# A two-layer language-model tower on one core: the second layer's q, k, v projections in rounded fp32 parts, and expert rows that are gated where they are made and added by the gathering DMA

## The chip, the cores and the metric

The kernel runs on one core of a Trainium2 chip. The metric is the device time of one execution in microseconds; lower is better. All times of this document are microseconds (us) unless marked ns. TensorE's two clock levels are 1.2 and 2.4 GHz; the profile gives the clock that was granted as a share of the upper one.

## The reference

4096 tokens (an array `x` of 32 x 128 token numbers below 2048) go through a token table and two layers. Cut to what matters:

```python
rec = gelu(codebook[index] @ W1 + b1) @ W2 + b2                    # 256 wide
h = rec + attn0(layernorm(rec))                                    # 16 heads of 16, softmax
# mixture of experts of layer 0: 8 routed experts, the 2 best of each token, and 2 shared ones
for e in range(8):
    y = y + gate_e[:, None] * ((silu(xt @ w1[e].T) * (xt @ w3[e].T)) @ w2[e].T)
h = h + y + shared(xt)
# attention of layer 1, with low-rank additions to the weights
qkv = x @ w_attn + b_attn + 2.0 * (x @ la @ lb)                    # x = layernorm(h)
k = fake_quant(k, kv_scale, kv_zero); v = fake_quant(v, kv_scale, kv_zero)   # clip, round
h = h + lora_linear(softmax(causal(q @ k.T / 4)) @ v, w_proj, ...)
h = h + bitlinear_ffn(layernorm(h))                                # inner width 1024
```

The work is done for 32 sequences of 128 tokens (`SEQ` = 32): a token's place in its sequence is the partition, and a causal mask holds within a sequence.

## The kernel before, in words

The five engines' instruction streams are written out by hand, with semaphores between them (`seen(engine, semaphore, i)` waits until item i is done). In order of time the stages are: a token table and a table of layer 0's q, k, v (to about 190 us), attention of layer 0 (to about 425), routing and the shared experts (to about 634), the 72 tiles of 128 routed rows (to about 861), attention of layer 1 (to about 1189), and the last feed-forward part.

Routing gives each token two places in a list of 72 x 128 rows, sorted by expert. GpSimd (`pool`) scatters the normalised rows `mxn` to the DRAM tensor `placed_x` at these places with 64 indirect DMAs (line 484), while the shared experts run. SyncE (`sp`) has filled `placed_x` with zeros before (line 335), and later loads it tile by tile into `ex` (two buffers, line 350). Each tile goes through its expert; VectorE (`dve`) copies the result from PSUM to `ey` (line 1562), and SyncE stores it to `placed_y`.

Attention of layer 1 works on one sequence per step, with a skew: in step s the engines work on the scores of sequence s, the transposed probabilities of s - 1, the output of s - 2 and s - 3, and ahead of that on the projections of s + 2. Each engine's order within a step is fixed:

- TensorE (`pe`): `scores(s)`, `on_turn(s-3)`, `x_turn(s+2)`, half of `p_turn(s-1)`, `o_turn(s-2)`, the other half, `project(s+2)`, `pv(s-1)`, `out_proj(s-3)`, `project_values(s+2)`.
- VectorE: `add(s-4)`, `values(s+1)`, `largest(s)` (row maxima of the scores), `clip(s+1)`, `shift(s)` (scores less maxima, which frees the score banks), `to_integer(s+1)`, `o_norm(s-2)`, `norm(s+3)`, moments of s + 4, and two `routed_add`s of s + 5.
- ScalarE (`act`): `o_copy`, `x_copy(s+2)`, four `p_copy`s, `q_copy(s+2)`, `exps(s)`, `raw_copy(s-1)`.
- GpSimd: `v_store(s)`, `gather_routed(s+6)` (two indirect DMAs from `placed_y` into `yrow`), `keys(s+1)`, `add_bias(s+3)`, `norm_scale(s+4)`.

`project` multiplies the transposed sequence `xT` with four blocks of 128 columns of the weights (two of q, two of k), each in two fp32 matmuls of 128 moving columns; `project_values` is two fp32 matmuls of 256 moving columns. Both write PSUM bank 6, through which `xT` passes too. `routed_add` multiplies a gathered row with its gate and adds it to the residual `resid`. The name `wqkv` in a row is the q, k, v weight, `banks` is PSUM.

Of the kernel before, what the change touches and what calls it, by code (L numbers as in the profile page):

```python
# [39 lines left out]
def build(nc, x_t, codebook_t, tok_w1, tok_b1, tok_w2, tok_b2,  # L40
# [27 lines left out]
    placed_x = nc.dram_tensor("placed_x", (NT * P, D), F32).ap()  # L68
    placed_y = nc.dram_tensor("placed_y", (NT * P, D), F32).ap()

    with ExitStack() as ctx:
# [34 lines left out]
        zeros = sb("zeros", [P, D])  # L106
# [35 lines left out]
        with ExitStack() as m_:  # L142
# [4 lines left out]
            mxn = sb("mxn", [P, SEQ, D], at=m_)  # L147
            mxT = sb("mxT", [P, 2, KD, GT], at=m_)
            with ExitStack() as a_:
# [11 lines left out]
                with ExitStack() as a1_:  # L161
                    stats = sb("stats", [P, 6], at=a1_)
                    mv = sb("mv", [P, 4, 2], at=a1_)
                    varp = sb("varp", [P, 2], at=a1_)
                    rstd = sb("rstd", [P, 2], at=a1_)
                    xn = sb("xn", [P, D], at=a1_)
                    xT = sb("xT", [P, KD, P], at=a1_)
                    kv = sb("kv", [P, 2, 2 * D], at=a1_)
                    V = sb("V", [P, 2, H, SLOT], at=a1_)
                    yrow = sb("yrow", [P, 2, TOP, D], at=a1_)  # L170
# [21 lines left out]
            with ExitStack() as e_:  # L192
                ex = sb("ex", [P, 2, D], at=e_)
# [6 lines left out]
                ey = sb("ey", [P, 2, D], at=e_)  # L200
        with ExitStack() as f_:
# [38 lines left out]
        names = ("stats aggr var rstd xn xT_psum xT qk_psum q k_read k v_psum v_read v chain s_psum rmax shifted prob pT_psum pT"  # L240
                 " o_psum oraw o2_psum rden onrm oT_psum oT y_psum resid biased").split()
        only_1 = "stats aggr var rstd xn xT_psum xT k_read v_psum v_read v chain biased".split()
        A = [{n: sem(f"a{i}_{n}") for n in names if i or n not in only_1} for i in range(2)]
        space_set = sem("space_set")
        M = {n: sem(f"m_{n}") for n in ("stats aggr var rstd xn xT_psum xT log_psum log route_psum route_exp route_max chain selected"
# [7 lines left out]
        y_gathered = [sem(f"y_gathered{b}") for b in range(2)]  # L253
        y_added, y_added_all = sem("y_added_first"), sem("y_added_both")
# [37 lines left out]
        def _(sp):  # L292
# [41 lines left out]
            for c in range(FILLS):  # L334
                sp.dma_start(placed_x[c * n * P:(c + 1) * n * P, :].rearrange("(n p) d -> p n d", p=P),
                             zeros[:].unsqueeze(1).broadcast_to([P, n, D])).then_inc(places_filled, 16)
# [10 lines left out]
            def tile_step(j, b):  # L347
                if has(j + 5, NT):
                    seen(sp, T["xT_psum"], j + 3, 1, 1, NT)
                    sp.dma_start(ex[:, 1 - b, :], tile_rows(placed_x, j + 5)).then_inc(tile_in[1 - b], 16)  # L350
# [13 lines left out]
        def _(pool):  # L364
# [52 lines left out]
            def attention(layer):  # L417
# [9 lines left out]
                def keys(s, b):  # L427
                    if has(s):
                        seen(pool, a["chain"], s, 2, 2)
                        seen(pool, a["s_psum"], s - 2)  # L430
                        k = kv[:, b, 0:D].rearrange("p (k n) -> p k n", k=KD)
# [4 lines left out]
                def v_store(s, b):  # L436
                    if has(s):
# [3 lines left out]
                        v = kv[:, b, D:2 * D].rearrange("p (h n) -> p h n", n=DH)  # L441
                        pool.tensor_scalar(V[:, b, :, 0:DH], v, minus_z[:, 0:1], kvs[:, 0:1], ALU.add, ALU.mult).then_inc(a["v"], 1)

                def gather_routed(s, b):
                    if has(s):
                        seen(pool, y_added_all, s - 2)
                        for c in range(TOP):
                            pool.indirect_dma_start(yrow[:, b, c, :], None, placed_y,  # L448
                                                    bass.IndirectOffsetOnAxis(ap=place[:, s, c:c + 1].bitcast(U32), axis=0))\
                                .then_inc(y_gathered[b], 16)  # L450
# [12 lines left out]
                def quant_step(s, b):  # L463
                    v_store(s, b)
                    gather_routed(s + 6, b)
                    keys(s + 1, 1 - b)
                    add_bias(s + 3)
                    norm_scale(s + 4, b)
# [6 lines left out]
                else:  # L475
                    skewed(pool, quant_step, SEQ, 6, 0)
# [5 lines left out]
            for s in range(SEQ):  # L482
                for c in range(TOP):
                    pool.indirect_dma_start(placed_x, bass.IndirectOffsetOnAxis(ap=place[:, s, c:c + 1].bitcast(U32), axis=0),  # L484
                                            mxn[:, s, :], None).then_inc(scattered, 16)
            for b in range(2):
                pool.wait_ge(tile_out[b], 16 * NT // 2)
# [47 lines left out]
        def _(pe):  # L535
# [117 lines left out]
            def attention(layer):  # L653
# [6 lines left out]
                else:  # L660
                    pe.wait_ge(T["y"], NT)

# [10 lines left out]
                def scores(s, b):  # L673
                    if has(s):
                        seen(pe, a["shifted"], s - 1)
                        seen(pe, a["k"], s)
                        seen(pe, a["q"], s)
# [22 lines left out]
                def x_turn(s):  # L700
                    if has(s):
                        seen(pe, a["xn"], s)
                        seen(pe, a["v_read"], s - 1)
# [27 lines left out]
                def project(s):  # L731
                    if has(s):
                        seen(pe, a["xT"], s)
                        for n in range(4):
                            for k in range(KD):
                                mm = pe.matmul(PS[:, 6, n * P:(n + 1) * P], wqkv[layer][:, k, n * P:(n + 1) * P], xT[:, k, :],  # L736
                                               start=(k == 0), stop=(k == KD - 1))
                        mm.then_inc(a["qk_psum"], 1)

                def project_values(s):  # L740
                    if has(s):
                        seen(pe, a["q"], s)
                        seen(pe, a["k_read"], s)
                        for k in range(KD):
                            mm = pe.matmul(PS[:, 6, 0:D], xT[:, k, :], wqkv[layer][:, k, 2 * D:3 * D],  # L745
                                           start=(k == 0), stop=(k == KD - 1))
# [26 lines left out]
                def step(s, b):  # L773
                    scores(s, b)
                    on_turn(s - 3)
                    x_turn(s + 2)
# [3 lines left out]
                    project(s + 2)  # L780
# [20 lines left out]
                else:  # L801
                    skewed(pe, step, SEQ, 2, 3)
# [68 lines left out]
            def tile_turn(j, b):  # L871
                if has(j, NT):
                    pe.wait_ge(tile_in[b], pair(j) * 16 + (32 if b == 0 else 16))
                    seen(pe, T["xT"], j - 1, 1, 1, NT)
                    for k in range(KD):
                        mm = pe.transpose(PS[:, 2, k * P:(k + 1) * P], ex[:, b, k * P:(k + 1) * P], ident[:])
# [96 lines left out]
        def _(act):  # L973
# [35 lines left out]
            def attention(layer):  # L1009
                a = A[layer]  # L1010

                def x_copy(s):
                    if has(s):
                        seen(act, a["xT_psum"], s)
                        nc.scalar.copy(xT[:].rearrange("p k n -> p (k n)"), PS[:, 6, 0:D]).then_inc(a["xT"], 1)
# [13 lines left out]
                def q_copy(s, b):  # L1029
                    if has(s):  # L1030
                        seen(act, a["qk_psum"], s)
                        seen(act, a["s_psum"], s - 2)
                        if layer == 0:
                            nc.scalar.mul(qT[:, b].rearrange("p k n -> p (k n)"), PS[:, 6, 0:D], DH ** -0.5).then_inc(a["q"], 1)
                            k = PS[:, 6, D:2 * D].rearrange("p (k n) -> p k n", k=KD)
                            for e in range(2):
                                ins = nc.scalar.mul(k_pair[:, b, :, e, :], k, half[:, e:e + 1])
                            ins.then_inc(a["k"], 1)
                        else:
                            for k in range(KD):  # L1040
                                ins = nc.scalar.activation(qT[:, b, k, :], PS[:, 6, k * P:(k + 1) * P], ACT.Identity,
                                                           bias=bq_scaled[:, k:k + 1], scale=DH ** -0.5)
                            ins.then_inc(a["q"], 1)
                            seen(act, a["v"], s - 2)
                            for k in range(KD):
                                ins = nc.scalar.activation(kv[:, b, k * P:(k + 1) * P], PS[:, 6, D + k * P:D + (k + 1) * P], ACT.Identity,
                                                           bias=kbias[:, k:k + 1], scale=kvinv[:, 0:1])
                            ins.then_inc(a["k_read"], 1)
# [13 lines left out]
                def step(s, b):  # L1062
                    o_copy(s - 3)
                    x_copy(s + 2)
                    p_copy(s - 1, 1 - b)
                    q_copy(s + 2, b)
# [16 lines left out]
                else:  # L1083
                    skewed(act, step, SEQ, 2, 3)
# [107 lines left out]
        def _(dve):  # L1192
# [96 lines left out]
            def group_norm(u):  # L1289
                if has(u):  # L1290
                    g, t, b = u // GS, u % GS, u // GS % 2
                    seen(dve, M["rstd"], g, 1, 1, G)
                    dve.tensor_scalar(mxn[:, u, :], resid[:, u], mmv[:, b, t, 0:1], mrstd[:, t:t + 1],
# [8 lines left out]
            def attention(layer):  # L1302
# [36 lines left out]
                def values(s, b):  # L1339
                    if has(s):  # L1340
                        seen(dve, a["v_psum"], s)
                        seen(dve, a["v"], s - 2)
                        dve.scalar_tensor_tensor(kv[:, b, D:2 * D], PS[:, 6, 0:D], kvinv[:, 0:1], bv[:], ALU.mult, ALU.add)\
                           .then_inc(a["v_read"], 1)

                def clip(s, b):
                    if has(s):
                        seen(dve, a["k_read"], s)
                        seen(dve, a["v_read"], s)
                        dve.tensor_scalar(kv[:, b, :], kv[:, b, :], 0.0, 255.0, ALU.max, ALU.min).then_inc(a["chain"], 1)  # L1350
# [370 lines left out]
```

## Time and profile before

| | |
|---|---|
| median of 3 runs | 1356.52 us (1356.49 to 1357.2) |
| the profiled execution | 1357.17 us, of which the span of the profile is 1355.1 |
| TensorE matmuls busy | 1219.3 us (90%) |
| VectorE, ScalarE, GpSimd busy | 845.4 (62%), 631.3 (47%), 405.3 (30%) |
| mean granted clock | 0.972 |

A share of busy time is an average over the stages. For this change the stages are read one by one, and in attention of layer 1 a single step is read.

### The profile page before, as it was taken

Reading aid. Unit: us, or ns where it says so; the run is one execution under the profiler, and the core shown is the slowest. Engines: PE = TensorE matmul, PEld = TensorE weight load, DVE = VectorE, ACT = ScalarE, POOL = GpSimd, SP = SyncE. Lnnn points to the kernel's source line nnn. Section 1 sums busy time; section 2 is a strip of 40 time slices with the busy share of each in tenths; the row PEclk is TensorE's granted clock in tenths of the full one; section 3 lists DMA queues with packets and bytes.
Section 4 is the critical chain, followed back from the end, with each engine's and each line's share of the span. In section 5 each row is a group of like instructions: output and inputs, shape, how many; then the busy total and the mean of one; then the engine's idle time right before and its main releaser. Section 6 shows DMA issues by size and latency. Waiting matters only on the chain.

```text
span 1355.1 us, 25546 instructions
## 1 busy us (share of the span) xinstructions
PE 1219.3 (90%) x9554; PEld 857.3 (63%) x9554; DVE 845.4 (62%) x1593; ACT 631.3 (47%) x1148; POOL 405.3 (30%) x535
## 2 busy tenths in 40 slices
PE   7999947999998999998999999589999999677776
PEld 4566635777776456665666666368888888545554
DVE  1532106899996563433333433369999998589996
ACT  2222216888886211111333333147777777545544
POOL 1010022333320047600000000446666553155553
PEclk9899979999999999999999999779999999989999
DMA  7332169533330012200222222211111110000001
GB/s 250 103 139 79 74 234 387 197 100 99 99 93 3 1 59 105 86 1 15 79 90 90 86 86 89 67 32 33 29 29 33 33 33 2 1 12 29 24 28 35
DMA packets 64054, 103.82 MB, mean 77 GB/s; under 512 B 9088, under 2 KB 47664, under 8 KB 63424
## 3 DMA queue, kind: packets, MB, share of 16 engines
q1 hardware_dynamic: 50528, 58.14, 12.8%
q0 software_dynamic: 13408, 44.05, 10.2%
q8 instruction: 80, 1.31, 0.4%
q14 instruction: 38, 0.31, 0.1%
HBM read 60.22 MB, written 41.94 MB: 75 GB/s over the span
## 4 chain that ended last, share of the span: by engine, by line
PE 78%; DVE 9%; ACT 5%; DMA 3%; issue 3%; POOL 1%; POOLq 0%; SPq 0%; DVEq 0%; ACTq 0%
PE banks L892 9%; PE banks L831 8%; PE banks L728 7%; PE banks L902 5%; PE banks L736 5%; PE banks L560 4%; PE banks L770 4%; PE banks L757 4%; PE banks L569 4%; PE banks L847 4%; PE banks L686 4%; DVE fp L1617 3%; PE banks L745 2%; DMA record<-qkv_table,idx 2%; PE banks L586 2%
## 5 line engine op out<-in xcount | busy, mean ns | idle before, releaser
L1329 DVE TENSOR_REDUCE rmax<-banks 128x16 f32<-128x2048 f32 x64 | 146.6, 2291 | 68.2 <-PE banks L686 68.2
L448 POOL DMA_INDIRECT yrow<-placed_y,place x64 | 63.6, 993 | 310.4 <-DMA placed_y<-ey 294.6
L728 PE MATMUL banks<-ident,prob 128*128 128x128 f32 x1024 | 140.1, 281 | 15.9 <-ACT prob L1027 10.7
L1027 ACT COPY prob<-banks 128x512 f32<-128x512 f32 x256 | 137.9, 591 | 19.8 <-PE banks L728 19.4
L1336 DVE TENSOR_TENSOR prob<-banks,rmax 128x2048 f32<-128x2048 f32 x64 | 146.4, 2287 | 1.1
L892 PE MATMUL banks<-w_sb,exT 128*128 x288 | 138.2, 603 | 0.3 <-issue 0.3
L728 PEld LDWEIGHTS banks<-ident,prob 128*128 128x128 f32 x1024 | 112.6, 142 | 30.0 <-ACT prob L1027 17.8
L1054 ACT ACTIVATE prob<-prob 128x2048 f32<-128x2048 f32 x64 | 122.7, 1918 | 18.2 <-DVE prob L1336 18.2
L1552 DVE SCALAR_TENSOR_TENSOR eact<-etanh,banks 128x256 f32<-128x256 f32 x72 | 30.3, 421 | 136.4 <-ACT etanh L1143 136.4
L831 PE MATMUL banks<-mxT,w_sb 128*128 128x512 f32 x256 | 112.6, 593 | 0.8 <-ACT mxT L1102 0.8
L943 PE MATMUL banks<-wgu_q,fxT 128*128 128x512 bf16 x256 | 67.8, 390 | 34.5 <-DVE fp L1617 33.2
L831 PEld LDWEIGHTS banks<-mxT,w_sb 128*128 128x128 f32 x256 | 48.0, 190 | 55.0 <-issue 53.6
L484 POOL DMA_INDIRECT placed_x<-mxn,place x64 | 61.5, 961 | 65.3 <-DVE tile_expert L1507 46.1
L902 PEld LDWEIGHTS banks<-w_sb,ehT 128*128 128x128 f32 x288 | 54.6, 190 | 38.8 <-issue 35.0
L902 PE MATMUL banks<-w_sb,ehT 128*128 x288 | 74.1, 380 | 1.1 <-ACT ehT L1137 1.1
L407 POOL DMA_INDIRECT resid<-token_table,idx x32 | 30.7, 959 | 147.6 <-PE banks L757 117.4
L1114 ACT ACTIVATE tnh<-banks 128x512 f32<-128x512 f32 x32 | 19.1, 597 | 118.4 <-PE banks L831 118.4
L892 PEld LDWEIGHTS banks<-w_sb,exT 128*128 128x128 f32 x288 | 50.0, 194 | 36.3 <-issue 36.3
L686 PE MATMUL banks<-k_pair,qT 32*128 32x256 f32 x1024 | 72.8, 403 | 0.0
L1143 ACT ACTIVATE etanh<-banks 128x256 f32<-128x256 f32 x72 | 27.6, 383 | 96.2 <-PE banks L892 96.2
L433 POOL TENSOR_SCALAR k_pair<-kv,minus_z,half_s 128x256 f32<-128x256 f32 x64 | 38.4, 605 | 113.2 <-DVE kv L1355 113.2
L770 PE MATMUL banks<-wout,oT 128*128 128x256 f32 x256 | 69.1, 392 | 0.9 <-ACT oT L1021 0.9
(203 smaller groups left out, 2462.3 us busy)
## 6 DMA issues: line engine op xcount, KB each, us to landing
placed_x<-zeros SPq DMA_DIRECT2D x8, 1152.0 KB, 14.5
ex<-placed_x SPq DMA_DIRECT2D x72, 128.0 KB, 2.1
placed_y<-ey SPq DMA_DIRECT2D x72, 128.0 KB, 1.7
qkv_table<-trec SPq DMA_DIRECT2D x16, 512.0 KB, 2.6
w_sb<-in_w SPq DMA_DIRECT2D x10, 512.0 KB, 10.6
wst<-in_w_gu POOLq DMA_DIRECT2D x4, 1024.0 KB, 6.2
out<-resid SPq DMA_DIRECT2D x32, 128.0 KB, 1.7
w_sb<-in_w SPq DMA_DIRECT2D x10, 256.0 KB, 11.3
```

The lines of the kernel that those rows point to most:

```text
L686: mm = pe.matmul(PS[:, n, kb * 2 * P:(kb + 1) * 2 * P], qT[rows, b, kb, :], k_pair[rows, b, kb].rearrange("p e k -> p (e k)"), start=False ...
L728: mm = pe.transpose(PS[:, 4 + r % 2, c * P:(c + 1) * P], prob[:, b, 4 * r + c, :], ident[:])
L736: mm = pe.matmul(PS[:, 6, n * P:(n + 1) * P], wqkv[layer][:, k, n * P:(n + 1) * P], xT[:, k, :], start=(k == 0), stop=(k == KD - 1))
L770: mm = pe.matmul(PS[:, 6 - layer, 0:D], oT[:, k, :], wout[layer][:, k, :], start=(k == 0), stop=(k == KD - 1))
L831: mm = pe.matmul(PS[:, 2 * h + u], w13_sb[:, E + e, k, u * INTER + h * P:u * INTER + (h + 1) * P], mxT[:, b, k, :], start=(k == 0), stop=( ...
L892: mm = pe.matmul(PS[:, b], exT[:, b, k, :], w13_sb[:, bass.ds(e, 1), k, :].rearrange("p a n -> p (a n)"), start=(k == 0), stop=(k == KD - 1))
L902: mm = pe.matmul(PS[:, 4 + b, 0:D], ehT[:, k, :], w2_sb[:, bass.ds(e, 1), k, :].rearrange("p a n -> p (a n)"), start=(k == 0), stop=(k == ...
L943: mm = pe.matmul(PS[:, n], fxT[:, s // 2 % 2, s % 2, k, :], wgu_q[:, k, n * 512:(n + 1) * 512], start=(k == 0), stop=(k == KD - 1))
L1027: nc.scalar.copy(prob[:, b, 4 * r:4 * r + 4, :].rearrange("p a n -> p (a n)"), PS[:, 4 + r % 2, :]).then_inc(a["pT"], 1)
L1054: nc.scalar.activation(v, v, ACT.Exp).then_inc(a["prob"], 1)
L1329: dve.tensor_reduce(rmax[:], sc, AX.X, ALU.max).then_inc(a["rmax"], 1)
L1336: dve.tensor_tensor(prob[:, b], sc, spread(rmax[:], P), ALU.subtract).then_inc(a["shifted"], 1)
```

## The change

Four things are edited.

1. **Projections of layer 1.** x and the weights are each split into two float32r parts, a rounded one (`hi`) and the rest (`lo`), and a product is made of three matmuls (`three_terms`): hi x hi, lo x hi, hi x lo. `project(s, b)` now makes, in every even step, k for the two sequences s + 2 and s + 3, and in every odd step q for the same two, with 256 moving columns: 12 matmuls a step. `project_values` takes 6. `x_copy` (now of s + 3) writes `xT_hi`, and a new VectorE instruction `x_low(s+3)`, between `clip` and `shift`, writes the rest. `project` waits for `xT` of s + 3, which `x_low` counts. `pair_copy` takes the place of layer 1's `q_copy`.
2. **The weight split**, two GpSimd instructions of 128 x 1536, stands ahead of attention of layer 1, behind the scatter.
3. **Gates.** The gate rides as the 257th element of each scattered row (`ROW`), so that `placed_x`, `mxn`, `zeros` and `ex` have rows of 1028 bytes. The scatter runs in two halves, with a small copy of the gates ahead of each and a wait for the first half to land. `ex` has 8 buffers. VectorE multiplies by the gate where it copied before (line 1562).
4. **Adding.** `gather_first` and `gather_second` are indirect DMAs that add (`compute_op=ALU.add`) straight into `resid`; the second of a sequence waits for the first to land. `routed_add` and `yrow` go. The norm runs one sequence further ahead, so the loops of layer 1 begin one step earlier.

```diff
+    ROW = D + 1
+    LOADED = 8
...
+            xT_hi = sb("xT_hi", [P, 2, KD, 2, P], F32R, at=l_)
+            xT_lo = sb("xT_lo", [P, 2, KD, 2, P], F32R, at=l_)
+            kv = sb("kv", [P, 4, 2 * D], at=l_)
+            w1_hi = sb("w1_hi", [P, KD, 3 * D], F32R, at=l_)
+            w1_lo = sb("w1_lo", [P, KD, 3 * D], F32R, at=l_)
...
+                def gather_first(s, b):
+                    if has(s):
+                        pool.indirect_dma_start(resid[:, s, :], None, placed_y,
+                                                bass.IndirectOffsetOnAxis(ap=place[:, s, 0:1].bitcast(U32), axis=0), compute_op=ALU.add)\
+                            .then_inc(y_first[b], 16)
+
+                def gather_second(s, b):
+                    if has(s):
+                        pool.wait_ge(y_first[b], pair(s) * 16 + 16)
+                        if has(s - 2):
+                            pool.wait_ge(y_both[b], pair(s - 2) * 16 + 16)
...
                 def quant_step(s, b):
                     v_store(s, b)
-                    gather_routed(s + 6, b)
+                    gather_first(s + 7, 1 - b)
                     keys(s + 1, 1 - b)
-                    add_bias(s + 3)
-                    norm_scale(s + 4, b)
+                    gather_second(s + 6, b)
+                    add_bias(s + 4)
+                    norm_scale(s + 5, 1 - b)
...
+            pool.tensor_copy(w1_hi[:], wqkv[1][:]).then_inc(w1_split, 1)
+            pool.wait_ge(w1_split, 1)
+            pool.tensor_tensor(w1_lo[:], wqkv[1][:], w1_hi[:].bitcast(F32), ALU.subtract).then_inc(w1_split, 1)
...
+                def three_terms(dst, x, w, w_moves, first, last):
+
+                    (x_hi, x_lo), (w_hi, w_lo) = x, w
+                    for n, (p, q) in enumerate(((x_hi, w_hi), (x_lo, w_hi), (x_hi, w_lo))):
+                        mm = pe.matmul(dst, p if w_moves else q, q if w_moves else p, start=first and n == 0, stop=last and n == 2)
+                    return mm
+
+                def project(s, b):
+
+                    u = s + 2 - b
+                    if has(u):
+                        seen(pe, a["xT"], min(s + 3, SEQ - 1))
+                        seen(pe, a["v_read"], s + 1)
+                        p = pair(u)
+                        for n in range(KD):
+                            at = (1 - b) * D + n * P
                             for k in range(KD):
-                                mm = pe.matmul(PS[:, 6, n * P:(n + 1) * P], wqkv[layer][:, k, n * P:(n + 1) * P], xT[:, k, :],
-                                               start=(k == 0), stop=(k == KD - 1))
+                                mm = three_terms(PS[:, 6, 2 * n * P:2 * (n + 1) * P],
+                                                 [x[:, p % 2, k].rearrange("p j n -> p (j n)") for x in (xT_hi, xT_lo)],
+                                                 [w[:, k, at:at + P] for w in (w1_hi, w1_lo)], False, k == 0, k == KD - 1)
...
                 def step(s, b):
                     scores(s, b)
                     on_turn(s - 3)
-                    x_turn(s + 2)
+                    x_turn(s + 3)
                     p_turn(s - 1, 1 - b, 0)
                     o_turn(s - 2)
                     p_turn(s - 1, 1 - b, 1)
-                    project(s + 2)
+                    project(s, b)
...
+                def x_low(s):
+                    if has(s):
+                        seen(dve, a["xT_hi"], s)
+                        hi = xT_hi[:, pair(s) % 2, :, s % 2, :]
+                        dve.tensor_tensor(xT_lo[:, pair(s) % 2, :, s % 2, :], PS[:, 6, 0:D].rearrange("p (k n) -> p k n", k=KD),
+                                          hi.bitcast(F32), ALU.subtract).then_inc(a["xT"], 1)
...
                     clip(s + 1, 1 - b)
+                    x_low(s + 3)
                     shift(s, b)
                     to_integer(s + 1, 1 - b)
                     o_norm(s - 2)
-                    norm(s + 3, 1 - b)
-                    seen(dve, y_added_all, s + 4)
-                    moments(s + 4, b)
-                    routed_add(s + 5, 1 - b, 0)
-                    seen(dve, a["stats"], s + 4)
-                    moments_end(s + 4, b)
-                    routed_add(s + 5, 1 - b, 1)
+                    norm(s + 4, b)
+                    if has(s + 5):
+                        dve.wait_ge(y_both[1 - b], pair(s + 5) * 16 + 16)
+                    moments(s + 5, 1 - b)
+                    seen(dve, a["stats"], s + 5)
+                    moments_end(s + 5, 1 - b)
...
-                    dve.tensor_copy(ey[:, b, :], PS[:, 4 + b, 0:D]).then_inc(T["y"], 1)
+                    dve.tensor_scalar(ey[:, b, :], PS[:, 4 + b, 0:D], ex[:, j % LOADED, D:], None, ALU.mult).then_inc(T["y"], 1)
```

## Rows read from the trace of the kernel before

**Rows 1.** Windows: stretch, length, busy (PE, PEld, DVE, ACT, POOL), clock, DMA share, GB/s.

```profile
634.00:861.00 227.00, 221.59 (x864) 138.61 (x864) 85.54 (x218) 74.38 (x216) 0.00 (x0) 0.98 0.28 84
861.00:905.00 44.00, 24.44 (x157) 19.54 (x158) 22.97 (x46) 9.71 (x21) 25.35 (x31) 0.65 0.18 52
905.00:1164.00 259.00, 256.26 (x3298) 217.94 (x3296) 238.68 (x394) 187.14 (x348) 145.06 (x193) 1.00 0.09 26
```

**Rows 2.** Chain that ended last, one steady step: start, length, what.

```profile
1009.21 1.79 PE banks L736 x16
...
1013.06 0.86 PE banks L745 x4
1013.93 0.34 PE banks L681 x16
...
1015.77 0.87 PE banks L728 x8
...
1018.03 0.33 PE banks L736 x3
```

**Rows 3.** Timeline of one steady step: start, length, engine, line, what.

```profile
1003.99 0.46 DVE L1373 SCALAR_TENSOR_TENSOR resid<-yrow,gate,resid 128x256 f32<-128x256 f32 x1
...
1004.65 0.68 DVE L1373 SCALAR_TENSOR_TENSOR resid<-yrow,gate,resid 128x256 f32<-128x256 f32 x1
...
1005.04 0.40 PE L681 MATMUL banks<-column_b,causal_b 32*128 32x128 bf16 x16
...
1006.44 2.29 DVE L1329 TENSOR_REDUCE rmax<-banks 128x16 f32<-128x2048 f32 x1 [0.39 <-PE banks L686]
...
1008.98 2.28 DVE L1336 TENSOR_TENSOR prob<-banks,rmax 128x2048 f32<-128x2048 f32 x1
1009.04 1.95 PE L736 MATMUL banks<-xT,wqkv 128*128 128x128 f32 x16
...
1011.70 1.20 POOL L433 TENSOR_SCALAR k_pair<-kv,minus_z,half_s 128x256 f32<-128x256 f32 x2 [2.92 <-DVE kv L1355]
...
1013.86 0.40 PE L681 MATMUL banks<-column_b,causal_b 32*128 32x128 bf16 x16
```

**Rows 4.** Groups by line and shape in 920.99 to 1150.33: busy, mean ns.

```profile
L728 PEld LDWEIGHTS banks<-ident,prob 128*128 128x128 f32 x416 | 45.2, 140 | 2.9
...
L1046 ACT ACTIVATE kv<-banks,kbias,kvinv 128x128 f32<-128x128 f32 x52 | 21.0, 463 | 0.0
...
L1364 DVE TENSOR_TENSOR resid<-resid,banks 128x256 f32<-128x256 f32 x26 | 10.6, 408 | 0.6 <-PE banks L770 0.6
```

**Rows 5.** The chain that ended last, in the last feed-forward part.

```profile
1260.08 0.89 PE banks L962 x8
```

**Rows 6.** Timeline, expert tiles: four matmuls without and with a wait.

```profile
852.99 1.03 PE L902 MATMUL banks<-w_sb,ehT 128*128 x4
...
859.48 1.12 PE L902 MATMUL banks<-w_sb,ehT 128*128 x4 [0.55 <-ACT ehT L1137]
```

**Rows 7.** Timeline of the start of attention of layer 1.

```profile
863.54 0.99 POOL L448 DMA_INDIRECT yrow<-placed_y,place  x1 [294.59 <-DMA placed_y<-ey]
...
873.80 3.45 PE L736 MATMUL banks<-xT,wqkv 128*128 128x128 f32 x16 [0.80 <-ACT xT L1015]
...
888.90 0.61 PE L681 MATMUL banks<-column_b,causal_b 32*128 32x128 bf16 x16
```

**Rows 8.** View of the tile `yrow`: its 64 gathers, issue to landing.

```profile
DMA to landing us min/median/max: 2.7/2.8/4.5
```

**Rows 9.** View of `placed_x`: duration ns min/median/max, first and last start.

```profile
L350 SPq DMA_DIRECT2D ex<-placed_x x72: 319/432/739, 634.9 to 846.1; - x72
L484 POOL DMA_INDIRECT placed_x<-mxn,place x64: 956/960/1040, 488.3 to 568.0; - x64
L335 SPq DMA_DIRECT2D placed_x<-zeros x8: 869/3750/5876, 209.5 to 235.7; - x8
```

**Rows 10.** Chain that ended last, start of attention of layer 0.

```profile
234.65 6.90 DMA record<-qkv_table,idx
```

More of the change, by code:

```diff
@@ L676, in scores @@
                         seen(pe, a["k"], s)
-                        seen(pe, a["q"], s)
+                        if layer == 0:
+                            seen(pe, a["q"], s)
+                        else:
+                            seen(pe, a["q"], pair(s), 1, 1, HALF)
                         for c in range(4):
@@ L801, in attention @@
                 else:
-                    skewed(pe, step, SEQ, 2, 3)
+                    skewed(pe, step, SEQ, 3, 3)
             attention(0)
@@ L1032, in q_copy @@
                         seen(act, a["s_psum"], s - 2)
[L1033 to L1038, printed above, removed]
-                        else:
[L1040 to L1046, printed above, removed]
+                        nc.scalar.mul(qT[:, b].rearrange("p k n -> p (k n)"), PS[:, 6, 0:D], DH ** -0.5).then_inc(a["q"], 1)
@@ new lines, in q_copy, with pair_copy @@
+                        k = PS[:, 6, D:2 * D].rearrange("p (k n) -> p k n", k=KD)
+                        for e in range(2):
+                            ins = nc.scalar.mul(k_pair[:, b, :, e, :], k, half[:, e:e + 1])
+                        ins.then_inc(a["k"], 1)
+                def pair_copy(s, b):
+                    u = s + 2 - b
+                    if has(u):
+                        seen(act, a["qk_psum"], pair(u), b + 1, 2, HALF)
+                        if b == 0:
+                            seen(act, a["v"], u - 3)
+                        else:
+                            seen(act, a["s_psum"], u - 1)
+                        for k in range(KD):
+                            two = PS[:, 6, 2 * k * P:2 * (k + 1) * P].rearrange("p (j n) -> p j n", j=2)
+                            if b == 0:
+                                ins = nc.scalar.activation(kv[:, u % 4:u % 4 + 2, k * P:(k + 1) * P], two, ACT.Identity,
@@ L1047, in q_copy @@
                                                            bias=kbias[:, k:k + 1], scale=kvinv[:, 0:1])
-                            ins.then_inc(a["k_read"], 1)
+                            else:
+                                ins = nc.scalar.activation(qT[:, :, k, :], two, ACT.Identity, bias=bq_scaled[:, k:k + 1], scale=DH ** -0.5)
+                        ins.then_inc(a["q"] if b else a["k_read"], 1)
                 def exps(s, b):
@@ L1415, in attention @@
                 else:
[L1416 removed]
+                    skewed(dve, step, SEQ, 6, 4)
             attention(0)
```

102 lines of the change are left out of this document (50 added, 52 removed).

## The prediction

> **What bounds the kernel now.** I read the page first for the stages, then the windows, the chain that ended last, the timeline of one steady step, the groups by line and shape, and at the end the views of the tiles that the gates and the DMAs touch.
>
> The windows show where the edits fall. During the expert tiles TensorE is busy 221.59 of 227 us and GpSimd not at all; in the steady part of layer 1's attention TensorE is busy 256.26 of 259 us at the full clock, VectorE 238.68 [rows 1]. The start of that attention, 861 to 905, is the loose stretch: TensorE 24.44 of 44 us, at a mean clock of 0.65 [rows 1]. So most of what the projections save on TensorE could come off the time, as long as no other engine's loop is nearly as long. That is the question, and one step answers it.
>
> The steady period is 1013.86 - 1005.04 = 8.82 us [rows 3]. The chain is all TensorE: 1.79 for q and k, 0.86 for the values, and the rest for what the change leaves alone [rows 2]. I count from the start of a step's scores on TensorE. There the row maxima begin at +1.40, `shift` at +3.94, `project` at +4.00, `keys` of the next sequence at +6.66 (done +7.86), the next scores at +8.82 [rows 3]. The reader is to see two things. `project` begins almost at the moment at which `shift` begins, though neither waits for the other. And `keys`, which the next scores wait for, is done only 0.96 before them. These are two loops through VectorE that lie just under TensorE's period.
>
> **The change part by part.**
>
> *Projections, TensorE.* Before, 1.79 + 0.86 = 2.65 us a step [rows 2]. After, 12 + 6 = 18 matmuls with 256 moving columns in float32r. No row shows a float32r matmul. Below: bf16 with the same shape, 8 in 0.89, is 111 ns [rows 5]. Above: the transposes, one fp32 record each, 8 of 128 columns in 0.87, 109 ns, so 218 for 256 columns [rows 2]; and a whole fp32 product of 256 columns, 0.86 / 2 = 430 ns [rows 2]. Eight fp32 products of 128 columns take 1.79, 224 ns each, or 4.2 cycles at 2.4 GHz for a column; a rounded operand of which one part is enough has the form of the bf16 case. I take 111 ns: 18 x 0.111 = 2.00, a saving of 0.65. TensorE alone would then need 8.17.
>
> The Trainium skill, "FP8 and Floating Point Precision", TensorE Precision Notes, says that true fp32 goes through the array in four passes, while the reduced form reads four bytes and cuts them to 22 bits. By this rule the trace's 4.2 cycles are the four passes, and one pass of 256 columns is 107 ns, 1.92 us a step for 2.00 above; no row here shows the reduced form.
>
> *`x_low`, VectorE.* An elementwise instruction of 128x256 with a PSUM operand is 408 ns [rows 4]. It stands where `shift` began, so it runs from +3.94 to +4.35. `project` waits for it in every step, odd ones too. Restarting after a wait costs something between nothing and 0.09 (four matmuls in 1.12 where they take 1.03 [rows 6]) and the signal about 0.05; I take 0.10 in all. `project` starts at +4.45 in place of +4.00. This is the new wait: what is queued behind it on TensorE is the rest of the step, 4.82 before, 4.17 now. Period: 4.45 + 4.17 = 8.62, a gain of 0.20 of the 0.65.
>
> *The other loop.* `shift`, `to_integer` and `keys` move back by 0.41, so `keys` is done at +8.27 and scores can follow at about +8.35. This is under 8.62 and costs nothing, but it is the next bound.
>
> *VectorE's load.* Two `routed_add`s of 0.46 + 0.68 go [rows 3], 0.41 comes. VectorE had 8% free; it isn't the bound. The adds lay behind `shift`, so taking them away shortens neither loop.
>
> *ScalarE.* Two copies of 128 x 128 for q and two for k become two of 128 x 256. At 463 ns for 128 columns [rows 4], some 0.6 for 256: 1.2, done 1.33 + 0.2 + 1.2 = 2.7 after `project` starts. The values wait for that, and are reached at 1.33 + 2.06 = 3.4 (the 2.06 is what lies between 1011.00 and 1013.06 [rows 2]). Hidden with 0.7 over. q is now written one step ahead of its use and not two; it is ready at about +7.2 of the step before. Costs nothing.
>
> *The adding DMAs.* The trace has no accumulating DMA. Two plain gathers a step hold GpSimd 0.99 each [rows 7] and land in 2.8 (longest 4.5) [rows 8]. GpSimd idles 2.92 before `keys` [rows 3], where the first stands; the second comes after `keys`. Either may cost some 1.4 more before `keys` is late. The sum in `resid` is awaited by the moments at about +7.9; it was issued at about -0.2, so landing has 8 us. From plain (2.8) up to 8 it costs nothing in the steady part. In the start it is serial: second behind first, and sequence 1 before the first `project`.
>
> *The start.* 863.54 plus 2.8 for the first landing, three more issues of about 1.27 and 2.8 again give 871.9, and the moments, scale, norm, transpose, copy and `x_low` of sequence 1 about 4.9: the first `project` at 876.8 where it was 873.80 [rows 7], 3.0 later. By the first scores (888.90 [rows 7]) it gets back, at half clock, 2 x (3.45 - 12 x 0.222) = 1.6 on q and k, 0.8 on the values and 0.9 on ScalarE's copies, and loses 1.0 in two waits for `x_low`: +0.7. Slower landing adds twice its excess.
>
> *Work with cover.* The scatter ended at 569 and the first `ex` load came at 634.9 [rows 9]; the wait between the halves and the small copies, about 4 us, hide under the shared experts. Without this cover they would cost those 4. The weight split is two GpSimd instructions of a few us each, in stages in which it does nothing (0.00 in 634 to 861 [rows 1]). The gate's multiply takes the place of a copy of the same size under TensorE. The loads of `ex` stay as far ahead as they were.
>
> *Fills.* `placed_x` is filled with 1028-byte rows, beside which layer 0's first gathers wait: one took 6.90 [rows 10] against 2.8 [rows 8]. If odd rows slow the fills much, one more such wait may come, 4.1; I take nothing.
>
> **Sum.** Steps 0 to 29 have a `project`: 30 x 0.20 = 6.0 less, 0.7 more at the start: -5.3. The profiled execution took 1357.17, so 1351.9; the median of the runs is 0.65 lower, so **1351**. What a measurement tells from no change is about 0.2%, 2.7 us.
>
> **The rivals.**
>
> *The wait for `x_low` is shorter or covered* (1338 to 1343). If maxima and `shift` run ahead, the loop through `keys` paces: 8.35, 30 x 0.47 = 14, 1343. TensorE alone: 30 x 0.65, 1338. For it: VectorE is lighter. Against: the maxima can't start before the scores end, and from there to `x_low` nothing was removed. 14%.
>
> *It comes out even* (about 1356). The period has 0.20 to lose: a strided write in `x_low` of 0.5 and a restart of 0.2 take it, or a start with slower landings. 17%.
>
> *Weight loads pace the float32r matmuls: slower* (1367). Each of the 18 has its own load, and fp32 loads of one record are 140 ns [rows 4]. They overlapped with matmuls of 109, which speaks against. The point that decides is 122 ns: 4.45 + 2.17 + 18 x 0.122 = 8.82. At 140 the period is 9.14, 30 x 0.32 + 0.7 = +10.3. 13%.
>
> *float32r streams at half rate: much slower* (1409). At the 218 of the transposes the step has 3.92 for 2.65, a period of 10.54, +51.6 + 0.7. For it: all four-byte records here run at two cycles a column or slower. Against: a transpose may be bound by its load of 128 columns, and an fp32 record may hold two passes. 12%. The Trainium skill, "Perfetto Trace Analysis", Engine Utilization, halves the array's output rate for the mode that it names FP32_LOW_HIGH; the two records of each fp32 product here run at that rate, and were float32r of this kind, its 213 ns would give this rival's result.
>
> *Adding DMAs land late* (above 1360). It decides from 8 us of landing, each us beyond costs up to 30. Nothing here comes near. 4%.
>
> **How the numbers follow.** Forecast (a wait for `x_low` paces, 1346 to 1354 as its own range) 40%, the others as given. Faster 40 + 14 = 54, same 17, slower 13 + 12 + 4 = 29. The range leaves out the half rate, late landings and the last few of the best case: 1338 to 1366.
>
> **What would show it.** TensorE idle before `project`, released by `x_low`, about 0.4 a step; a period near 8.62 in place of 8.82; q and k in about 1.33 a step, values 0.67; `keys` still ahead of the scores by some 0.3; the indirect DMAs' holds near 1.0 and landings near 3; expert tiles, layer 0 and the last part as before. I am wrong if a float32r matmul is over 122 ns, if `project` is released by something else, or if the start loses more than 3 us.

## The result and the profile after: 15 us slower, none of it in the steady steps

The kernel after takes **1372.13 us** (median of 4 runs, 1370.45 to 1373.1); the kernel before took 1356.86 in the same job (4 runs, 1356.49 to 1358.91). The ratio is 1.0108, 95% interval 1.0095 to 1.0121. The forecast of 1351 and its range, 1338 to 1366, were both missed. The profiled execution took 1372.93, its span is 1371.1: 16.0 more than before's 1355.1.

Where the 16.0 lie is found with four anchors that both traces have: the last write of `ey`, the scores of sequence 2 and of sequence 28 in layer 1, and the end.

| stretch | before | after | difference |
|---|---|---|---|
| start to the last `ey` | 860.64 | 870.88 | +10.2 |
| to the scores of sequence 2 | 47.93 (to 908.57) | 53.01 (to 923.89) | +5.1 |
| 26 steady steps, to sequence 28 | 228.77 (to 1137.34) | 228.73 (to 1152.62) | 0.0 |
| the rest | 217.8 (to 1355.1) | 218.5 (to 1371.1) | +0.7 |

**The first 10.2 arise in the start of layer 0's attention.** This is the chain that ended last in the kernel after, where the kernel before had a landing of 6.90 [rows 10]; the columns are start, length, what.

```profile
220.09 9.93 DMA record<-qkv_table,idx
...
231.18 1.71 PE banks L759 x8
...
239.23 10.39 DMA record<-qkv_table,idx
```

Two gathers of `record` are awaited in a row in both kernels; before, they took 7.17 and 6.90. They travel while SyncE's fills of `placed_x` with zeros are under way. The view of `placed_x` after shows the fills themselves: duration in ns (min/median/max), first and last start. They stand against 3750 and 235.7 [rows 9].

```profile
L343 SPq DMA_DIRECT2D placed_x<-zeros x8: 939/5611/6641, 210.5 to 244.4; - x8
```

TensorE, which these gathers leave idle, is also granted less clock there: the window shows 0.84 and 330 GB/s, where the same window before has 0.98 and 387; from 235 to 262 it is 0.87 for 1.00. So the 10.2 have four parts, rounded: 2.8 and 3.5 are longer landings, and 1.8 and 2.2 lie in the work behind each of them, part of it at the lower level. (From the first gather to the second it is 19.14, before 14.60; what is left lies behind the second.) Eight transposes take 1.71 in the chain above, against 0.87 at the full clock [rows 2]. The scatter, the gate copies and the weight split cost nothing: `ex` is first loaded at 645.1 and not 634.9 [rows 9], the same 10.2 later, and the scatter had ended 60 us before.

```profile
210.00:235.00 25.00, 17.29 (x213) 13.93 (x210) 15.02 (x10) 17.27 (x29) 4.33 (x5) 0.84 1.08 330
```

**The steady step.** Here is the chain through one step after (the layout of [rows 2]).

```profile
...
1004.11 0.04 DVE rmax L1383
1004.14 0.99 issue
1005.13 0.02 DVEq L271
1005.15 1.17 issue
1006.32 0.42 DVE kv L1404
1006.73 0.34 DVE xT_lo L1424
...
1007.12 1.70 PE banks L766 x12
1008.82 1.01 PE banks L803 x32
1009.83 1.06 PE banks L816 x4
1010.89 0.71 PE banks L766 x6
1011.60 0.34 PE banks L712 x16
1011.93 0.97 PE banks L717 x16
```

The period is 1011.52 - 1002.71 = 8.81 us, before's 8.82 [rows 3], by another road. Before, the chain stayed on TensorE. Now it leaves it when the scores end, goes through VectorE's row maxima (the issues and the `rmax` piece are that one instruction of 2.29), `clip` and `x_low`, and returns with `project`. The timeline puts the new wait in place; the bracket is the idle time and who ended it.

```profile
1002.71 0.40 PE L712 MATMUL banks<-column_b,causal_b 32*128 32x128 bf16 x16
...
1004.11 2.29 DVE L1383 TENSOR_REDUCE rmax<-banks 128x16 f32<-128x2048 f32 x1 [0.81 <-PE banks L717]
...
1006.32 0.42 DVE L1404 TENSOR_SCALAR kv<-kv 128x512 f32<-128x512 f32 x1
...
1006.65 0.42 DVE L1424 TENSOR_TENSOR xT_lo<-banks,xT_hi 128x256 fp32r<-128x256 f32 x1
...
1007.12 0.39 PE L766 MATMUL banks<-xT_hi,w_hi 128*128 128x256 f32 x1 [0.25 <-DVE xT_lo L1424]
1007.34 0.28 PE L766 MATMUL banks<-xT_lo,w_hi 128*128 128x256 f32 x1
1007.46 0.28 PE L766 MATMUL banks<-xT_hi,w_lo 128*128 128x256 f32 x1
```

`project` starts at 1007.12 - 1002.71 = +4.41, and from there to the next scores TensorE needs 4.40. float32r matmuls of 256 columns follow each other 0.12 apart; the records overlap, so the price of one is this distance and not its length of 0.28.

**The start of layer 1's attention.** The chain after, from the last `ey` to the first `project` (at 873.80 before [rows 7]):

```profile
870.88 0.49 DVE ey L1613
...
873.88 3.82 DMA resid<-placed_y,place
...
877.96 1.54 POOL resid L464
...
879.80 1.55 POOL resid L455
...
882.66 1.17 POOL rstd L472
...
885.91 3.77 DMA resid<-placed_y,place
...
889.70 0.44 DVE stats L1429
...
890.45 0.42 DVE xT_lo L1424
...
890.91 2.94 PE banks L766 x12
```

Two things are to be seen. The adding gathers are dearer than plain ones: their records on GpSimd are 1.54 to 1.65 long where that of a plain one is 0.99 [rows 7], two in a row begin 1.84 to 2.01 apart where the plain ones began 1.25 to 1.42 apart, and they land in 3.8 where those took 2.8 [rows 8]. And `x_low` stands in VectorE's order behind moments that wait for such a landing. The first `project` comes 20.03 after the last `ey`, and not 13.16.

### The profile page after: what moved, and what is told of

Same layout as the page of the kernel before. It is cut to its first block, busy times and chain, and to the rows that moved or that the text cites. A ratio compares the mean times of both kernels' runs of the same rounds, so it can differ in the third digit from the quotient of the medians.

```text
span 1371.1 us, 25445 instructions
## 1 busy us (share of the span) xinstructions
PE 1218.0 (89%) x9490; PEld 856.2 (62%) x9490; DVE 836.8 (61%) x1561; ACT 619.2 (45%) x1084; POOL 440.2 (32%) x539
## 4 chain that ended last, share of the span: by engine, by line
PE 71%; DVE 10%; issue 7%; ACT 5%; DMA 4%; POOL 1%; POOLq 0%; DVEq 0%; SPq 0%; ACTq 0%
PE banks L938 9%; PE banks L877 8%; PE banks L766 6%; PE banks L948 5%; PE banks L587 4%; PE banks L803 4%; PE banks L816 4%; PE banks L717 4%; PE banks L596 4%; PE banks L893 4%; PE banks L759 3%; DMA record<-qkv_table,idx 3%; DVE fp L1668 3%; PE banks L613 2%; PE banks L712 1%
## 5 line engine op out<-in xcount | busy, mean ns | idle before, releaser
L759 PE MATMUL banks<-ident,prob 128*128 128x128 f32 x1024 | 141.9, 283 | 15.5 <-ACT prob L1074 10.2
L455 POOL DMA_INDIRECT resid<-placed_y,place x32 | 52.1, 1628 | 264.7 <-DMA placed_y<-ey 259.0
```

Of the source, the lines that this page charges most:

```text
L759: mm = pe.transpose(PS[:, 4 + r % 2, c * P:(c + 1) * P], prob[:, b, 4 * r + c, :], ident[:])
```

## The experiments

All ratios are to the kernel before, run beside them on the same chip.

**Rows of zeros of 1024 bytes** (the kernel after, and only this edit).

```diff
-                sp.dma_start(placed_x[c * n * P:(c + 1) * n * P, :].rearrange("(n p) d -> p n d", p=P),
-                             zeros[:].unsqueeze(1).broadcast_to([P, n, ROW])).then_inc(places_filled, 16)
+                sp.dma_start(even_x[c * n * P:(c + 1) * n * P, :].rearrange("(n p) d -> p n d", p=P),
+                             zeros[:, 0:D].unsqueeze(1).broadcast_to([P, n, D])).then_inc(places_filled, 16)
```

`even_x` is the same memory seen as rows of 1024 bytes; a ninth, small DMA fills what is left.

> The changed kernel, in which the same bytes of the DRAM tensor of placed rows are filled with zeros as rows of 1024 bytes (nine DMAs over the flat tensor) in place of rows of 1028. Theory one (the odd row form slows the fills, and the gathers at the start of layer 0's attention wait behind them): the third and fourth awaited gather go from 9.9 and 10.4 us back to about 7, the steady part of layer 0 begins some 10 us earlier, and the time falls from 1372 to about 1362. Rival (the fills are slow for another reason, the place of the tensor or its size): nothing moves, 1372.

Measured: 1364.92 us, ratio 1.0057 (1.0040 to 1.0073). The last `ey` is at 861.17, 9.7 sooner. The two gathers of the chain are back at before's price:

```profile
220.36 6.97 DMA record<-qkv_table,idx
...
234.76 7.08 DMA record<-qkv_table,idx
```

The window 210 to 235 has clock 0.97 and 386 GB/s again. So the form of the zero rows made the loss in this stretch. The edit changes their length and with it where each begins; no run separates the two. It doesn't make the change a gain: the kernel is still 0.6% slower than before.

The Trainium skill, "DMA: Bandwidth & Descriptors", How a descriptor splits into AXI transactions, says that a piece is cut at 256-byte boundaries: a row of 1024 bytes that starts on one is 4 transactions, and one of 1028 bytes touches 5 wherever it starts. My estimate from this is 1.25 times the time, if the time goes with the number of transactions. The trace agrees in size, though no view here counts transactions: the eight fills held SyncE's queue from 210.5 to 251.0 in place of 209.5 to 241.6, 1.26 times as long, and the rate of the window fell from 387 to 330 GB/s, 1.17 times.

**Fills later** (the kernel after; SyncE waits until layer 0 has finished 8 sequences before it fills).

```diff
+            sp.wait_ge(A[0]["resid"], 8)
             for c in range(FILLS):
```

> The changed kernel with its eight fills, 1028-byte rows as they are, issued only when eight sequences of layer 0's attention are done. Theory one (collision with the first gathers is what costs): the start loses no more than the weight loads cost it, so more than the 10.3 us comes back, because the kernel before paid for its fills too: 1358 to 1361. Rival (the fills hold up whichever gathers they meet): the loss moves to a later step and the time stays at 1368 to 1372.

Measured: 1374.96 us, ratio 1.0137 (1.0115 to 1.0158). The start of layer 0 is undisturbed: the gather of `record` at 220.14 lands in 4.27. Two gathers further on are awaited instead. TensorE wants a gather's record about 6.3 after its issue there too (the first of the two is issued at 280.64, and TensorE idles from 286.97), so that moving the fills only moves the loss.

```profile
280.64 11.83 DMA record<-qkv_table,idx
...
301.55 10.54 DMA record<-qkv_table,idx
```

**No low part of x** (the kernel after without `x_low`; the second term reads `xT_hi` again, so the low part of x is left out of q, k and v; the number of matmuls is the same).

```diff
-                    x_low(s + 3)
-                                                 [x[...] for x in (xT_hi, xT_lo)],
+                                                 [x[...] for x in (xT_hi, xT_hi)],
```

> The changed kernel without the VectorE instruction that makes the low part of x; the matmuls that read the low part read the rounded part again, so their number and form stay and the low part is left out of the result. Theory one (the wait for that instruction costs the steady step of layer 1's attention all that the shorter projections gave): the period falls from 8.82 to about 8.3, the 8.32 that TensorE's work adds up to or the 8.35 of the loop through the keys, some 29 steps, 1372 to 1357. Rival (the projections in three parts are as long as the fp32 ones they replace, and VectorE's wait lies beside them): the period stays at 8.8.

Measured: 1354.39 us, ratio 0.9984 (0.9973 to 0.9996), with the 1028-byte fills still in it. The period is 8.30 and all TensorE; q or k takes 1.43, the values 0.71:

```profile
1006.47 1.43 PE banks L767 x12
1007.89 1.01 PE banks L804 x32
1008.90 1.06 PE banks L817 x4
1009.97 0.71 PE banks L767 x6
```

So 18 matmuls cost 2.14 for before's 1.79 + 0.86 = 2.65 [rows 2]. The difference of 0.51 is what the parts are worth, 8.82 to 8.30, and `x_low`'s wait takes all of it. The timeline of the same step shows where:

```profile
1002.30 0.40 PE L712 MATMUL banks<-column_b,causal_b 32*128 32x128 bf16 x16
...
1006.22 0.49 PE L767 MATMUL banks<-xT_hi,w_hi 128*128 128x256 f32 x2
1006.55 0.28 PE L767 MATMUL banks<-xT_hi,w_lo 128*128 128x256 f32 x1
...
1010.61 0.40 PE L712 MATMUL banks<-column_b,causal_b 32*128 32x128 bf16 x16
```

`project` starts at +3.92 in place of +4.41, and from there to the next scores TensorE needs 4.39, as in the kernel after (4.40). So the wait costs 0.49 ahead of `project` and nothing measurable behind it. The start is back too: the scores of sequence 2 come 47.87 after the last `ey` (before 47.93, after 53.01), with the adding gathers still in place.

**Plain gathers** (the kernel after; rows gathered into `yrow`, and VectorE adds them, two instructions a step).

```diff
-                    gather_first(s + 7, 1 - b)
+                    gather_routed(s + 7, 1 - b)
                     keys(s + 1, 1 - b)
-                    gather_second(s + 6, b)
...
+                    routed_add(s + 6, b, 0)
                     seen(dve, a["stats"], s + 5)
                     moments_end(s + 5, 1 - b)
+                    routed_add(s + 6, b, 1)
```

> The changed kernel, in which the gated rows are gathered without adding, into the two buffers of the kernel before, and VectorE adds them (two plain adds a sequence). Theory one (the adding DMA costs GpSimd 1.6 us in place of 1.0 and lands after 3.8 in place of 2.8, which delays the start of layer 1's attention): the first scores come about 3.6 us earlier relative to the last expert tile, and the period stays at 8.82, since VectorE has just room for the two adds: 1368 to 1369. Rival one (the start is late because of the pairing of sequences and the extra step ahead): the start stays and the time is 1372. Rival two (VectorE becomes the bound with two adds and the low part): the period grows to 8.9 or 9.0 and the time to 1372 or more.

Measured: 1375.98 us, ratio 1.0137 (1.0119 to 1.0155). The period grows to 9.03 (1094.02 to 1103.05). This is 200 us of the steady stretch, in the columns of [rows 1]; the kernel after has 179.20 for VectorE.

```profile
931.00:1131.00 200.00, 190.04 (x2453) 161.49 (x2455) 196.23 (x337) 133.87 (x222) 119.35 (x157) 1.00 0.11 31
```

VectorE looks full, but its two additions are not what makes the step longer. The chain is that of the kernel after, and in it only `clip` is longer. It runs while the second gather of the step holds GpSimd:

```profile
1097.06 0.95 POOL L459 DMA_INDIRECT yrow<-placed_y,place  x1 [0.30 <-issue]
...
1097.62 0.64 DVE L1398 TENSOR_SCALAR kv<-kv 128x512 f32<-128x512 f32 x1
...
1133.75 0.42 DVE L1398 TENSOR_SCALAR kv<-kv 128x512 f32<-128x512 f32 x1
1134.08 0.42 DVE L1428 TENSOR_TENSOR xT_lo<-banks,xT_hi 128x256 fp32r<-128x256 f32 x1
```

The lower two lines are from the step of sequence 25, the first without a gather. VectorE still makes its two additions in this step, but `clip` takes 0.42 and the period is 8.82 (1130.14 to 1138.96). In the steps of sequences 4 to 24 `clip` takes 0.63 to 0.65, `project` starts at +4.62 to +4.64, and 4.39 to 4.41 follow: periods of 9.01 to 9.05. So the 0.2 a step is the `clip` beside a plain gather, ahead of `x_low`. Why a gather holds up a `clip` is not shown. In the kernel after the adding gather starts 0.5 before `clip`, and `clip` stays at 0.42.

The records of GpSimd need care in the kernel after. Those behind an adding gather are long, but they overlap:

```profile
1002.24 1.60 POOL L464 DMA_INDIRECT resid<-placed_y,place  x1 [0.16 <-issue]
1003.26 1.35 POOL L477 TENSOR_TENSOR resid<-resid,bproj 128x256 f32<-128x256 f32 x1
1003.95 1.20 POOL L472 TENSOR_TENSOR rstd<-varp,minus_half 128x1 f32<-128x1 f32 x1
1004.51 1.16 POOL L451 TENSOR_SCALAR V<-kv,minus_z,kvs 128x256 f32<-128x256 f32 x1
```

The bias begins 0.58 before the gather's record ends, and the four take 3.43 from start to end. With plain gathers bias, scale and V alone take 2.19 (1003.01 to 1005.20) behind one another; here they end 1.83 after the adding gather. So their longer records are overlap, and no longer work is to be seen in them. The scores of sequence 2 come 50.80 after the last `ey`.

**The low part first** (1024-byte rows of zeros, and two lines of VectorE change places).

```diff
                     largest(s, b)
-                    clip(s + 1, 1 - b)
                     x_low(s + 3)
+                    clip(s + 1, 1 - b)
                     shift(s, b)
```

> The changed kernel with two edits: rows of zeros written as 1024 bytes, and VectorE subtracts the low part (x_low) ahead of clip instead of behind it. Theory one (in the steady stretch the one binding wait is project's for the low part, 0.48 us after the last transposition of probabilities): the low part ends 0.34 us sooner, at about +4.1 from the start of the scores instead of +4.4, and the period goes from 8.82 to 8.45 to 8.50 us; over some 30 steps that is 10 to 11 us, so 1354 us against the 1364.9 of the same kernel with clip first. Rival (the loop of the keys, clip to to_integer to the scores, binds at 8.8 by itself): clip 0.34 us later leaves the period at 8.8 or lengthens it, 1364 to 1370 us.

Measured: **1354.45 us**, ratio **0.9979 (0.9969 to 0.9990)**: 0.2% faster than the kernel before, where the kernel after is 1.1% slower. The chain is TensorE's again:

```profile
1009.43 0.95 PE banks L762 x8
1010.38 1.59 PE banks L769 x12
1011.97 1.01 PE banks L806 x32
```

The period is 8.48; `project` starts at 1010.29 - 1006.21 = +4.08, 0.33 sooner than in the kernel after. With no low part it started at +3.92, so the low part is still 0.16 late. The keys' loop, later by one instruction, doesn't bind. The loss in the start of layer 1 remains (52.58 to the scores of sequence 2).

**The rows part alone** (the kernel before with gated rows, two-pass scatter, eight `ex` buffers and adding gathers, 1024-byte rows of zeros; projections as before).

```diff
                     v_store(s, b)
-                    gather_routed(s + 6, b)
+                    gather_first(s + 6, b)
                     keys(s + 1, 1 - b)
+                    gather_second(s + 5, 1 - b)
                     add_bias(s + 3)
```

> The kernel before with the rows part of the change alone: gated rows, scatter in two passes, eight buffers of ex, adding gathers; projections in fp32 and one sequence at a time as before; rows of zeros written as 1024 bytes. Theory one (TensorE alone sets the period of before, so VectorE's two additions less bring nothing there): period 8.82 us as before, the start of the second attention 1.5 to 3 us longer for the adding transfers, 1358 to 1361 us. Rival (VectorE sets a part of before's period): period 8.6 us or less, 1350 to 1353 us. Second rival (adding transfers hold GpSimd so long that the keys come late): period 9.0 us, about 1366 us.

Measured: 1359.84 us, ratio 1.0016 (1.0006 to 1.0026). The period is 8.82 with the same TensorE chain as before's; freeing VectorE of two additions brings nothing. Its first `project` is 15.09 after the last `ey` (before 13.16), yet the scores of sequence 2 come after 47.89, as before: adding gathers by themselves cost the start nothing by then. Its last `ey` is 1.7 later than before's; no cause was tested for that small difference.

**Half the columns** (the kernel of "the low part first", but `project` moves one sequence's 128 columns, which leaves out q and k of every second sequence).

```diff
-                                mm = three_terms(PS[:, 6, 2 * n * P:2 * (n + 1) * P],
-                                                 [x[:, p % 2, k].rearrange("p j n -> p (j n)") for x in (xT_hi, xT_lo)],
+                                mm = three_terms(PS[:, 6, 2 * n * P:2 * n * P + P],
+                                                 [x[:, p % 2, k, 0, :] for x in (xT_hi, xT_lo)],
```

> The changed kernel as in the first run of this call (rows of zeros of 1024 bytes, low part ahead of clip), but project moves the 128 columns of one sequence instead of the 256 of two; it leaves out the queries and keys of every second sequence. Theory one (the 0.12 us from one rounded fp32 matmul to the next is set by the 256 moving columns): 12 of them come 0.06 to 0.07 us apart. Rival (it is set by the loading of 128 columns of weights, 0.19 us each in the rows): they still come 0.12 us apart.

Measured: 1349.83 us, a single run. The matmuls come 0.11 apart in place of 0.12.

```profile
1009.53 0.28 PE L769 MATMUL banks<-xT_lo,w_hi 128*128 128x128 f32 x1
1009.64 0.28 PE L769 MATMUL banks<-xT_hi,w_lo 128*128 128x128 f32 x1
1009.75 0.28 PE L769 MATMUL banks<-xT_hi,w_hi 128*128 128x128 f32 x1
```

My theory of 0.06 to 0.07 falls. With half the columns only 8% goes, so something that goes with every matmul, most likely the load of 128 columns of weights ahead of each, sets a floor of 0.11 here. The loads' own rows are 190 ns each, but they overlap. Neither is the 256-column case quite the load's: it is 0.01 above that floor. A kernel that loads once for two matmuls was not tried.

**The start of layer 1, from four of these.** The stretch from the last `ey` to the scores of sequence 2:

| | plain gathers | adding gathers |
|---|---|---|
| without `x_low` | 47.93 (before) | 47.89 (rows alone), 47.87 (no low part) |
| with `x_low` | 50.80 (plain gathers) | 53.01 (after) |

Without `x_low` the gathers' price disappears by the third step. With it 2.9 are lost on plain gathers and 5.1 on adding ones; the other kernels with both show 52.58 to 53.58, so half a microsecond is not to be read from one trace. Where that goes is in the chain after: `x_low` stands in it twice before the first scores, once behind moments that wait for an adding gather, and then behind the maxima and `clip` in each step. From the scores of sequence 0 to those of sequence 1 it is 11.14 after, at a granted clock of 0.50, and 7.94 with no low part, at 1.00. The mean clock in the 44 us from 871 is 0.57 after, in the 44 from 872 with no low part 0.69, and in the 44 from 861 before 0.65 [rows 1]. How much of the loss is the waits' own, and how much the clock that came with them, no run separates.

## Why the prediction failed, step by step

- **The fills, taken at nothing, cost 10.2.** This is the largest miss, and it alone puts the time outside the range. The prediction named the place and the wait, priced one more such wait at 4.1, and then took nothing, since no row showed a 1028-byte row. The 4.1 was too small for what could come: both gathers of that stretch were lengthened (2.8 and 3.5), and the work behind them took 1.8 and 2.2 more, part of it at the lower clock. The 2.8 that it was measured against was also another gather's; the same gather without fills beside it lands in 4.27. And this cost entered neither the forecast nor a rival. It did not by itself turn the sign: without it the kernel is still slower (ratio 1.0057).
- **The gain of 0.20 a step was 0.00.** That `x_low` would be the wait that takes the place of TensorE's own time was right, and its moment nearly exact: +4.45 predicted, +4.41 measured. What failed is the other term, "4.17 now": it is 4.40. It isn't a restart after the wait, as the run with no low part, where `project` waits for nothing, has 4.39. Of the 0.23, about 0.10 is the matmuls' distance (119 ns for 111, twelve times), about 0.10 is that the second of the twelve starts 0.22 after the first and not 0.12, and 0.04 is the values (0.71 for 0.67). So the rival "it comes out even" describes the steady part, by a saving on TensorE that is smaller than forecast, and not by the slower `x_low` or restart that it named.
- **TensorE alone** needs 8.30, not 8.17. The point that decides was 122 ns; the measured 119 is just below it, and half rate is excluded.
- **The keys' loop** at 8.35 didn't bind. Swapping `clip` and `x_low` lengthened it by one instruction and the period still fell to 8.48.
- **The start** was +5.1 and not +0.7. Two adding gathers in a row begin 1.84 to 2.01 apart and not 1.27, and land in 3.8 and not 2.8; for the landing the prediction said that an excess counts twice. The sum on record is also 1.0 short: 863.54 + 2.8 + 3 x 1.27 + 2.8 is 873.0, not 871.9. The first `project` moved by 6.9 and not 3.0. But the runs show that this alone would be regained (47.87 and 47.89 without `x_low`); what isn't regained comes with `x_low` in VectorE's order, two waits priced at 1.0 together.
- **VectorE isn't the bound** was right, and not only because the adds went: with the low part and two adds the period is still 8.82 in the step that has no gather (sequence 25 of the plain gathers).
- **Right:** the scatter, the gates, the weight split, the loads of `ex` and, in the steady steps, ScalarE's wider copies cost nothing that the trace shows; the steady adding gathers are hidden (a period of 8.82 with and without them).

The sum by what was measured: 10.2 for the fills, 5.1 for the start, 0.0 for the steady steps, 0.7 for the rest, 16.0.

## What to carry to other kernels

When one element is added to a row, look at every DMA that moves such rows, the harmless fill with zeros too, and ask who is gathering meanwhile; here the row could be 257 elements and the fill still go out in pieces of 1024 bytes. When an engine's gain is paid with a new step on another engine, put that step first in the other's order: two lines changed places turned a gain of nothing into 0.34 us a step. A cost that no row bounds belongs into the forecast at some value, or among the rivals, above all where it stands beside a wait on the chain. And before a long record is called slow work, look whether the next one begins before it ends.

## What the runs showed of the hardware

- A float32r matmul of 256 moving columns comes every 119 ns at the full clock (12 in 1.43), one of 128 every 0.11 us (half the columns). Three terms for 256 columns are 0.36 us; before, two sequences' 128 columns of true fp32 cost 2 x 0.224 = 0.45.
- In a group of twelve the third starts 0.34 after the first when the first has waited for its operand (1007.12 to 1007.46), and 0.33 when it has not (1006.22 to 1006.55, no low part); from then on they come every 0.12.
- Two indirect DMAs that add begin 1.84 to 2.01 apart on GpSimd where two plain ones begin 1.25 to 1.42 apart, and land in 3.8 for 2.8. The records behind an adding one overlap with it and with each other, so that their lengths (1.35, 1.20 and 1.16 in the step shown) are not their price.
- A VectorE `clip` of 128x512 took 0.63 to 0.65 and not 0.42 when it began 0.56 after a plain gather on GpSimd. In the rows part alone it took 0.50 to 0.78 in most steps, where it began 0.55 to 0.82 after an adding one; there it was off the chain. Only the first of the two is shown to cost time, 0.2 a step.
